# Layer 0 of a two-layer graph network: one tile of each round is selected on TensorE instead of gathered

## The diff under test

In layer 0, from round 4 to round 38, the last tile of each round's first group is no longer fetched by GpSimd. The table of layer 0 is split during rounds 1 and 2 into three bf16 parts, in nine pieces on ScalarE and VectorE, into buffers that layer 0 does not use. For each such round the 128 source indices of the tile are loaded to all partitions and shortened to int16 by ScalarE. VectorE compares them with the node numbers in ten pieces, one instruction each, two pieces after each group; TensorE multiplies each piece's one-hot blocks (49 for a round, 128 by 288 in bf16) into PSUM after the group's window sum; VectorE adds the three parts into the tile's place at the end of the round before. To make room in PSUM, three small results share a bank, and the middle piece uses one bank in place of two. Rounds 2 and 3 and the one before the last are written out instead of being passes of a loop, and no middle piece runs before round 4.

```diff
+BOOKED0 = 1
+FROM0 = 4
+ERA0 = 10
...
+        flat = [attr[:, :, :].rearrange("p s n -> p (s n)").bitcast(BF16),
+                x1[:, NB:NP // P, :].rearrange("p a d -> p (a d)").bitcast(BF16),
+                hot[:, :, :, :].rearrange("p s i e -> p (s i e)")]
+        ROOM = SLOTS * TILES * D * 2 // (3 * D2), (NP // P - NB) * 2 // 3
+        HOT_B = NB - sum(ROOM)
+        PART0 = 5
+        assert HOTS * PART0 * BOOKED0 * P + HOT_B * 3 * D2 <= HOTS * PART * HC
+
+        def shares(a, n, parts):
+            cuts = [a + n * i // parts for i in range(parts + 1)]
+            return list(zip(cuts, cuts[1:]))
+
+        TABLE0 = [(b, e, flat[0], 0) for b, e in shares(0, ROOM[0], 4)] + \
+            [(ROOM[0], ROOM[0] + ROOM[1], flat[1], ROOM[0])] + \
...
+            [(b, e, flat[2], sum(ROOM)) for b, e in shares(sum(ROOM), HOT_B, 3)]
+        PIECE0 = [NB * c // ERA0 for c in range(ERA0 + 1)]
...
-        p_top, p_topb, p_newp = bank[0][0:WIN, 0:P], bank[1][:, 0:WIN], bank[1][:, P:P + WIN]
+        p_top, p_topb, p_newp = bank[0][0:WIN, 0:P], bank[0][:, P:P + WIN], bank[0][:, P + WIN:P + 2 * WIN]
...
-        p_node, p_node2 = bank[6], bank[7]
+        p_node, p_node2 = bank[6], bank[6]
+        p_got0 = [bank[i][:, 0:3 * D2] for i in (1,)]
...
+        def in_era(e):
+            return not isinstance(e, int) or FROM0 <= e < ROUNDS
...
+        def era_at(it, u):
+
+            return it + 2 if u == SLOTS - 1 else it + 1
+
+        def pieces_at(u):
+
+            return (0, 1) if u == SLOTS - 1 else (2 * u + 2, 2 * u + 3)
...
+        SPLIT_AT = ((1, 0), (1, 1), (1, 2), (1, 3), (1, 4), (2, 1), (2, 2), (2, 3), (2, 4))
...
+            def load_split(g, u, e):
+                cut = P * (TILES - 1)
+                sp.dma_start(src_i[:, u, 0:TILES - 1], src[bass.ds(g * GE, cut)].rearrange("(p j) -> p j", j=TILES - 1))\
+                    .then_inc(e.src[u], 16)
+                sp.dma_start(dst_i[:, u, 0:TILES - 1], dst[bass.ds(g * GE, cut)].rearrange("(p j) -> p j", j=TILES - 1))\
+                    .then_inc(e.dst[u], 16)
+                sp.dma_start(dst_i[:, u, TILES - 1:TILES], dst[bass.ds(g * GE + cut, P)].rearrange("(p j) -> p j", j=1))\
+                    .then_inc(e.dst[u], 16)
+
+            def load_src0(it):
+
+                if not first_era(it, SLOTS - 1):
+                    sp.wait_ge(q_src16, it + 2)
+                for k in range(BOOKED0):
+                    sp.dma_start(src_all0[:, k * P:(k + 1) * P],
+                                 src[src_rows(it + 2, k)].rearrange("(p e) -> p e", p=1).broadcast_to([P, P]))\
+                        .then_inc(q_src, 16)
...
-                    for j in range(TILES - (e is e1 and booked(it, u))):
+                    for j in range(TILES - (booked(it, u) if e is e1 else booked0(it, u, ws[0]))):
...
-            groups(pool, gather(e0, table0, D2), alone=2)
+            groups(pool, gather(e0, table0, D2), alone=FROM0, apart=1)
...
-                    act.wait_ge(e0.rows[u], gathered(g, it))
+                    act.wait_ge(e0.rows[u], gathered0(g, it, u, w))
+                if booked0(it, u, w):
+                    act.wait_ge(q_out, it - FROM0 + 1)
                 act.activation(p_src, rows0(u, it)[:, :, D1], ACT.Copy).then_inc(t0.given, 1)
+
+            def split0(k):
+                if k > 0:
+                    act.wait_ge(h_rest, k)
+                    act.activation(table0_part(k - 1)[:, :, 1, :], table0_left(k - 1), ACT.Copy).then_inc(h_mid, 1)
+                if k < len(TABLE0):
+                    if TABLE0[k][2] is flat[2]:
+                        act.wait_ge(e0.free, 2 * SLOTS + SLOTS)
+                    act.activation(table0_part(k)[:, :, 0, :], table0_rows(k), ACT.Copy).then_inc(h_hi, 1)
+
+            def shorten_src0(it):
+
+                act.wait_ge(q_src, 16 * BOOKED0 * (it + 3 - FROM0))
+                if not first_era(it, SLOTS - 1):
+                    act.wait_ge(q_hot, (it + 2 - FROM0) * ERA0)
+                act.activation(src16_0, src_all0, ACT.Copy).then_inc(q_src16, 1)
...
+            def fetch0(it, u, c, n):
+
+                pe.wait_ge(q_hot, piece_no(it, u, c) + 1)
+                if c == 0:
+                    if first_era(it, u):
+                        pe.wait_ge(h_tab, len(TABLE0))
+                    else:
+                        pe.wait_ge(q_out, it + 2 - FROM0)
+                for i, a in enumerate(range(PIECE0[c], PIECE0[c + 1])):
+                    for t in range(n):
+                        last = pe.matmul(p_got0[t], hot0[:, c % HOTS, i, t * P:(t + 1) * P], table0_block(a),
+                                         start=a == 0, stop=a == NB - 1)
+                last.then_inc(q_done, 1)
...
+                if in_era(era_at(it, u)):
+                    for c in pieces_at(u):
+                        fetch0(it, u, c, fetched_at(it, u, w))
...
                 pe.wait_ge(m_col, c + 1)
+                pe.wait_ge(m_g, c + 1)
...
+            def split_rest0(k):
+
+                if k > 0:
+                    v.wait_ge(h_mid, k)
+                    v.tensor_tensor(table0_part(k - 1)[:, :, 2, :], table0_left(k - 1), table0_part(k - 1)[:, :, 1, :],
+                                    ALU.subtract).then_inc(h_tab, 1)
+                if k < len(TABLE0):
+                    v.wait_ge(h_hi, k + 1)
+                    if k > 0:
+                        v.wait_ge(h_tab, k)
+                    v.tensor_tensor(table0_left(k), table0_rows(k), table0_part(k)[:, :, 0, :], ALU.subtract)\
+                        .then_inc(h_rest, 1)
+
+            def taken0(it, n):
+
+                v.wait_ge(q_done, (it + 2 - FROM0) * ERA0)
+                for k in range(n):
+                    last = v.tensor_reduce(rows0(k, it + 1)[:, TILES - 1, :], p_got0[k].rearrange("p (k d) -> p d k", k=3),
+                                           AX.X, ALU.add)
+                last.then_inc(q_out, 1)
+
+            def marks0(it, u, c, n):
+
+                if c == 0:
+                    v.wait_ge(q_src16, it + 3)
+                if not first_era(it, u) or c >= HOTS:
+                    v.wait_ge(q_done, piece_no(it, u, c) - HOTS + 1)
+                assert n == P
+                a, b = PIECE0[c:c + 2]
+                v.tensor_tensor(hot0[:, c % HOTS, 0:b - a, 0:P], src16_0[:, None, 0:P].broadcast_to([P, b - a, P]),
+                                key[:, a:b, None].broadcast_to([P, b - a, P]), ALU.is_equal).then_inc(q_hot, 1)
...
+                    if split_step(it, u) is not None:
+                        split_rest0(split_step(it, u))
+                    if u == SLOTS - 1 and in_era(it + 1):
+                        taken0(it, booked_in(it + 1, w))
+                    if in_era(era_at(it, u)):
+                        for c in pieces_at(u):
+                            marks0(it, u, c, fetched_at(it, u, w) * P)
```

More of the change, by code:

```diff
@@ L214, in gnn, with table0_part, table0_block, table0_rows @@
         got = node[:, at_got:at_got + BOOKED * D].rearrange("p (u d) -> p u d", d=D)
+        flat = [attr[:, :, :].rearrange("p s n -> p (s n)").bitcast(BF16),
[12 more added lines that the diff above has]
+        PIECE0 = [NB * c // ERA0 for c in range(ERA0 + 1)]
+        assert max(b - a for a, b in zip(PIECE0, PIECE0[1:])) <= PART0 and ERA0 == 2 * SLOTS
+        assert all((e - b) * D2 <= RING * CB * D for b, e, _, _ in TABLE0)
+        def table0_part(k):
+            a, b, t, base = TABLE0[k]
+            return t[:, (a - base) * 3 * D2:(b - base) * 3 * D2].rearrange("p (a k d) -> p a k d", k=3, d=D2)
+        def table0_block(a):
+            k = next(k for k, (b, e, _, _) in enumerate(TABLE0) if b <= a < e)
+            return table0_part(k)[:, a - TABLE0[k][0], :, :].rearrange("p k d -> p (k d)")
+        def table0_rows(k):
+            a, b = TABLE0[k][0:2]
+            return x1[:, a:b, :]
+        def table0_left(k):
+            n = TABLE0[k][1] - TABLE0[k][0]
+            return rowu[:, :, :].rearrange("p r e -> p (r e)")[:, 0:n * D2].rearrange("p (a d) -> p a d", d=D2)
+        hot0 = flat[2][:, HOT_B * 3 * D2:HOT_B * 3 * D2 + HOTS * PART0 * BOOKED0 * P]\
+            .rearrange("p (s i e) -> p s i e", s=HOTS, i=PART0)
+        at_src0 = N + WIN
+        assert at_src0 + BOOKED0 * P <= NP
+        src_all0 = node[:, at_src0:at_src0 + BOOKED0 * P].bitcast(INT32)
+        src16_0 = node[:, NP + at_src0:NP + at_src0 + BOOKED0 * P // 2].bitcast(INT16)
         pair = ctx.enter_context(nc.psum_tensor("pair", [P, 2, 512], FP32))
@@ L282, in __init__ @@
                 self.dst = sems(f"e{n}_dst", SLOTS)
-                self.attr = sems(f"e{n}_attr", SLOTS)
+                self.attr = sems(f"e{n}_attr", SLOTS) if n else None
                 self.rows = sems(f"e{n}_rows", SLOTS)
@@ L287, in __init__ @@
                 self.acc = sem(f"e{n}_acc")
-                self.v = sem(f"e{n}_v")
+                self.v = None if n else sem(f"e{n}_v")
         class Top:
@@ L304, in __init__ @@
```

(121 more changed lines are left out.)

## What the kernel has to compute

```python
# layer 0: attention over the edges into each node, a self loop added
h = x @ W
a_src, a_dst = h @ att_src, h @ att_dst
e = leaky_relu(a_src[src] + a_dst[dst], 0.2)
e = exp(e - segment_max(e, dst)[dst])
alpha = e / (segment_sum(e, dst)[dst] + 1e-16)
x = layernorm(x + tanh(segment_sum(h[src] * alpha, dst) + bias))
# layer 1
h = gelu(x @ W_pre + b_pre)
x1 = x + segment_sum(h[src] * edge_attr, dst)
x = layernorm(x + x1 + gelu(gelu(x1 @ W1 + b1) @ W2 + b2))
```

## The kernel as it stood

| what | value |
|---|---|
| time, median of 3 runs | 3729.04 us (3727.38 to 3729.11) |
| the profiled execution's own time | 3727.95 us |
| its span | 3726.1 us |
| PE busy, whole span | 2391.3 us (64%) |
| DVE busy | 2437.9 us (65%) |
| ACT busy | 1283.4 us (34%) |
| POOL busy | 2784.1 us (75%) |
| chain that ended last | POOL 58%, issue 23%, PE 5%, DVE 4%, ACT 4%, DMA 2% |

### One profiled run, no edit

One profiled execution on the slowest core, in us unless ns is written; L12 is line 12 of the kernel. 1 busy time (PEld: TensorE's weight loads), 2 busy tenths in 40 slices (PEclk: granted clock), 3 DMA queues, 4 the chain that ended last, 5 costly groups with the idle time before them and its releaser, 6 DMA issues.

```text
span 3726.1 us, 66838 instructions
## 1 busy us (share of the span) xinstructions
PE 2391.3 (64%) x16640; PEld 1945.4 (52%) x16641; DVE 2437.9 (65%) x6240; ACT 1283.4 (34%) x3893; POOL 2784.1 (75%) x2950
## 2 busy tenths in 40 slices
PE   6433343444344444444445989989988989999887
PEld 3333333333333333333334777777767777777775
DVE  7544444444466666566666777777777788888785
ACT  5433343434455555555553111111111211121222
POOL 7777777777777777777775777777777777777776
PEclk7555555555555555555556999999999999999997
DMA  5222222222222222222224343443434443444443
GB/s 101 43 42 42 41 44 42 43 42 43 43 43 43 43 43 44 43 43 45 43 45 101 92 94 89 96 93 94 95 91 95 93 95 91 97 97 96 92 96 69
DMA packets 351631, 254.24 MB, mean 68 GB/s; under 512 B 254125, under 2 KB 279218, under 8 KB 351387
## 3 DMA queue, kind: packets, MB, share of 16 engines
q0 software_dynamic: 94016, 146.16, 19.3%
q1 hardware_dynamic: 242753, 99.71, 11.7%
q10 hardware_dynamic: 14618, 6.14, 0.6%
HBM read 244.43 MB, written 7.25 MB: 68 GB/s over the span
## 4 chain that ended last, share of the span: by engine, by line
POOL 58%; issue 23%; PE 5%; DVE 4%; ACT 4%; DMA 2%; ACTq 1%; DVEq 1%; POOLq 0%; SPq 0%
POOL rows L690 58%; PE bank L1080 4%; ACT onehot L747 1%; DMA rows<-table,src_i 1%; DMA src_i<-in_src_dram 1%; PE bank L1067 1%; ACT L790 1%; DVE score L1350 0%; ACT pair L767 0%; ACTq L740 0%; DVE hot L1494 0%; PE bank L1029 0%; PE bank L995 0%; DVE bst L1388 0%; DVE cand L1315 0%
## 5 line engine op out<-in xcount | busy, mean ns | idle before, releaser
L690 POOL DMA_INDIRECT rows<-table,src_i x2850 | 2697.3, 946 | 895.9 <-issue 860.2
L1080 PE MATMUL bank<-node,hot 128*128 128x288 bf16 x9310 | 1230.5, 295 | 28.8 <-issue 14.9
L995 PE MATMUL bank<-onehot,rows 128*97 128x72 f32 (+1 forms) x3048 | 584.9, 369 | 814.2 <-ACT onehot L777 814.2
L1080 PEld LDWEIGHTS bank<-node,hot 128*128 128x128 bf16 x9310 | 932.2, 101 | 284.6 <-issue 17.5
L995 PEld LDWEIGHTS bank<-onehot,rows 128*97 128x97 f32 x3048 | 530.7, 281 | 853.7 <-issue 791.1
L1494 DVE TENSOR_SCALAR hot<-node,key 128x642 bf16<-128x642 int16 x1862 | 870.3, 538 | 120.6 <-PE bank L1080 70.9
L900 ACT ACTIVATE pair<-dst_i 128x8 f32<-128x8 int32 x196 | 35.2, 180 | 1176.9 <-DVE rows L1520 917.0
L747 ACT ACTIVATE onehot<-iota,far_dst 128x72 f32 (+1 forms) x1564 | 384.4, 328 | 23.0
L1328 DVE SCALAR_TENSOR_TENSOR other<-onehot,bank 128x576 f32<-128x576 f32 (+1 forms) x196 | 121.7, 621 | 405.5 <-ACT bank L760 334.8
L1067 PE MATMUL bank<-onehot,rows 128*96 128x40 f32 (+1 forms) x3128 | 308.1, 256 | 91.1 <-DVE rows L1525 46.1
L1067 PEld LDWEIGHTS bank<-onehot,rows 128*96 128x96 f32 x3128 | 296.8, 170 | 113.5 <-issue 87.9
(11 more groups left out here) (202 smaller groups left out, 1914.7 us busy)
## 6 DMA issues: line engine op xcount, KB each, us to landing
attr<-in_edge_attr_dram SPq DMA_DIRECT2D x190, 336.0 KB
rows<-table,src_i POOLq DMA_INDIRECT x2850
node<-in_src_dram SPq DMA_DIRECT2D x195, 64.0 KB
attr<-in_edge_attr_dram SPq DMA_DIRECT2D x190, 48.0 KB
dst_i<-in_dst_dram SPq DMA_DIRECT2D x200, 4.0 KB
src_i<-in_src_dram SPq DMA_DIRECT2D x195, 4.0 KB
src_i<-in_src_dram SPq DMA_DIRECT2D x190, 3.5 KB
dst_i<-in_dst_dram SPq DMA_DIRECT2D x190, 3.5 KB
```

The source lines that it names most:

```text
L690: pool.indirect_dma_start(rows[:, u, j * width:(j + 1) * width], None, table, bass.IndirectOffsetOnAxis(ap=src_i[:, u, j:j + 1], axis=0))\
L995: last = pe.matmul(total[:, 0:w], rows0(u, it)[:, j, 0:D1], wide(weights, w)[:, j, :], start=j == 0, stop=j == most - 1)
L1080: last = pe.matmul(p_got[t], hot[:, c % HOTS, i, t * P:(t + 1) * P], tab[:, a, :, :].rearrange("p k d -> p (k d)"), start=a == 0, stop=a = ...
```

## Measured

The kernel now needs 0.81% more time.

The changed kernel takes 3758.93 us (median of 8 runs, 3754.44 to 3763.25) against 3728.63 us for the kernel before in the same runs: 1.0081 times as long, 95% interval 1.0070 to 1.0092. It is slower by 30.3 us, where about 30 us less was forecast.

The account below looks back on a forecast made before the run. GpSimd's fetches were taken to bound layer 0: 3729 us less 43.7 for dropped fetches plus 14 for VectorE's lag at its end gave about 3699 us, range 3683 to 3722.

Parts of the forecast that it names:

- GpSimd's fetches set the pace ... one costs 1.248 us: Layer 0: GpSimd's fetches bound the kernel at 1.248 us each, idle time between them almost all issue; 40 tiles take 49.9 us.
- The new instruction was priced from one of the same size: VectorE's ten comparisons a round, 6272 elements per partition, priced by the 128x576 instruction at 0.74 us: about 8.1 us.
- The lag of VectorE, charged with 14 us: Last rounds of layer 0: rounds with a middle take 54 us against GpSimd's 48.7, about 14 us carried into layer 1's start.
- The multiplies, counted as falling into idle time: TensorE's 49 multiplies a round were claimed to fit into its idle time, with no us charged.
- The room late in layer 0: From 1400 us on, 62.2 us of waits for landed rows in 550 us: 5.6 us a round against 8.5 us added.
- The saving: One tile dropped in each of 35 layer 0 rounds takes 43.7 us off the path if other engines keep up.
- The way to the other side that was named: Last eleven rounds of layer 0: all 8.5 us exposed, VectorE sets the pace, about 3737 us; slower overall given chance 0.07.

## Review

### Why the prediction was wrong

**The main cause.** The time went up by 30.3 us because the comparisons hold GpSimd's gathers. Each reads two tensors from SBUF at once, and a gather that starts meanwhile stands still until it ends, and then still needs 0.82 us: summed over layer 0, gathers ran 68.9 us longer than before, which outweighs the 43.7 us of the 35 dropped ones. With only the node numbers moved to PSUM, so that the same comparison reads one tensor from SBUF and still writes the same result there, the gathers were back at 0.947 us and the kernel took 3721.1 us in place of 3758.9. Comparisons of this kind put into the kernel before, with no gather dropped and no multiply or load added, made it 206 us longer, all of it in long gathers.

The Trainium skill, SBUF — State Buffer, section Who interferes with whom, says that a VectorE instruction with two SBUF inputs contends with a GpSimd instruction that reads SBUF; this case's traces agree, with gathers of 0.94 us going to up to 2.53 us. The same section infers from another measurement that such an instruction leaves descriptor generation alone; for a whole indirect gather, which also takes its indices from SBUF, the measurement decides otherwise. No run here tells the reading of the indices from the rest of the gather's start.

**Where it failed: "GpSimd's fetches set the pace ... one costs 1.248 us".** That the fetches set the pace was right, and stayed right: in the changed kernel GpSimd waits no more between gathers than before, 0.3 us each time. The step that failed is that this price would stay while VectorE's new work was counted as VectorE's time alone. The new instruction was priced from one of the same size (128x576 at 0.74 us), and that was near: 0.809 us was measured, 7.9 us a round against 8.1 forecast. But that one reads one tensor from SBUF and one from PSUM (its row says `onehot,bank`), the comparison two from SBUF. The rows showed the difference and it was not read. The trace of the kernel before had the effect itself, on a small scale. In a middle piece an fp32 instruction with two inputs in SBUF began 0.14 us before a gather; that gather took 1.13 us in place of 0.94 and ended 0.81 us after the instruction:

```profile
524.29 0.46 DVE L1419 TENSOR_TENSOR rowu<-rowu,x 128x288 f32<-128x288 f32 x1 [1.74 <-ACT rowu L796]
...
524.43 1.13 POOL L690 DMA_INDIRECT rows<-table,src_i  x1 [0.30 <-issue]
```

**The lag of VectorE, charged with 14 us.** In the changed kernel it costs little: nothing in waits and 4.6 us in the tail, which fits slowed gathers leaving VectorE time. It would have been mis-sized without the stalls as well. With the node numbers in PSUM GpSimd has 26.7 us more of waits and 6.1 us more of tail than before, 33 us, and the kernel gained 7 us where the forecast had 30. Two things were missing. With the comparisons left out and the rest of the change kept, 14.5 us still went into waits and tail; whether for the multiplies, for the sum of the parts, or because GpSimd's shorter rounds left VectorE less time for the middle pieces was not told apart. The multiplies, counted as falling into idle time, kept TensorE busy for 241.5 us per 910 in the changed kernel, about 13 us for a round's 49. And with two buffers for the comparisons' results, VectorE waited 50.3 us for the multiplies ahead of its comparisons; a late group took 8.40 us in place of 7.46. What these waits for buffers cost the kernel was not measured. The room late in layer 0 was also read from another engine: VectorE's slack was reckoned from 62.2 us of waits for landed rows, and these were ScalarE's; VectorE itself was busy for 351.0 of those 550 us.

**The saving.** 35 gathers of 1.248 us: the dropped work is real (1,529 gathers in layer 0 for 1,564), and its 43.7 us close the account to within 0.1 us.

**The way to the other side that was named** had VectorE set the pace late in layer 0, for 3737 us (its two terms, 30 us saved and 32 us lost, make 3731; the other 6 us, for slower middle pieces, had no number). The sign came out so by luck, since the mechanism was another: GpSimd did not wait for VectorE's results, it was stopped inside its own instructions, all along layer 0.

### What to carry to other kernels

Before giving VectorE work beside a GpSimd that gathers without pause, look at where each instruction's inputs lie: two tensors in SBUF can stop the gathers, one in SBUF and one in PSUM did not. In a profile the sign is a longer mean of the gather with the same idle time between gathers. And when a bottleneck is relieved, add up the next engine's whole loop, buffer waits included; here it took back 33 of 43.7 us once the stalls were gone.

### What was not expected of the hardware

- Only a gather's start is exposed. In the kernel with the comparisons alone, a comparison that began 0.18 to 0.78 us after a gather's start left it at 0.94 us, and one that began within 0.18 us of it, or ran at that start, held it. Of the 194 gathers that took over 0.96 us there, 184 ended 0.81 to 0.83 us after the comparisons.
- The price hangs on phase. 277.6 us of comparisons cost 68.9 us in one kernel, 287.4 us of nearly the same comparisons 209.9 us in another.
- The type of the data does not matter for it: the same int16 input and bf16 output ran beside gathers of 947 ns as soon as one of the two inputs lay in PSUM, and in the kernel before a gather beside an fp32 instruction with two inputs in SBUF took 1.13 us.
